# The last sixteen key tiles of a Perceiver layer, dealt out differently over twelve slots

**Profile.** One profiled execution on the slowest core, in us unless ns is written; L12 is line 12 of the kernel. 1 busy time (PEld: TensorE's weight loads), 2 busy tenths in 40 slices (PEclk: granted clock), 3 DMA queues, 4 the chain that ended last, 5 costly groups with the idle time before them and its releaser, 6 DMA issues. The chain is left out here.

```text
span 242.5 us, 3729 instructions
## 1 busy us (share of the span) xinstructions
PE 231.6 (96%) x1010; PEld 165.6 (68%) x1010; DVE 180.9 (75%) x331; ACT 175.8 (73%) x670; POOL 99.8 (41%) x150
## 2 busy tenths in 40 slices
PE   6989999999998999999999999999999888999995
PEld 5756768788886567656656757654366776888884
DVE  0855786699978798586887598798699578886631
ACT  3748998778896998869885766784674566977522
POOL 1000275045000489874648988668993102000000
PEclk9999999999999999999999999999999999999999
DMA  6999800000000000000490000035790930000000
GB/s 186 377 377 352 253 0 0 1 3 1 0 1 3 1 0 1 0 3 0 123 332 0 1 3 0 0 116 188 268 341 9 338 110 3 0 0 0 0 3 22
DMA packets 18724, 20.71 MB, mean 85 GB/s; under 512 B 2048, under 2 KB 17168, under 8 KB 18320
## 3 DMA queue, kind: packets, MB, share of 16 engines
q1 hardware_dynamic: 18560, 20.22, 25.0%
q10 hardware_dynamic: 144, 0.26, 0.3%
HBM read 20.35 MB, written 0.13 MB: 84 GB/s over the span
## 5 line engine op out<-in xcount | busy, mean ns | idle before, releaser
L476 POOL TENSOR_TENSOR p_sum<-p_sum,sT 128x512 f32<-128x512 f32 x50 | 66.4, 1328 | 15.1 <-ACT sT L919 8.9
L658 PE MATMUL bank<-sT,ctx_sb 128*128 128x512 f32 x128 | 57.9, 595 | 0.2 <-ACT sT L919 0.2
L959 ACT ACTIVATE bank<-bank 128x128 f32<-128x128 f32 x192 | 51.4, 270 | 6.8 <-PE bank L547 6.6
L1175 DVE TENSOR_TENSOR bank<-sT,bank 128x512 f32<-128x512 f32 x52 | 36.2, 695 | 9.2 <-ACT sT L905 7.6
L919 ACT ACTIVATE sT<-sT 128x1024 f32<-128x1024 f32 x31 | 33.1, 1072 | 11.2 <-DVE sT L1198 11.1
L658 PEld LDWEIGHTS bank<-sT,ctx_sb 128*128 128x128 f32 x128 | 23.5, 189 | 25.5 <-issue 21.0
L905 ACT ACTIVATE sT<-bank,rk 128x128 f32<-128x128 f32 x120 | 33.5, 383 | 7.4 <-PE bank L547 7.2
L1198 DVE TENSOR_TENSOR sT<-sT,bank 128x1024 f32<-128x1024 f32 x31 | 37.2, 1214 | 0.3 <-issue 0.3
L959 ACT ACTIVATION_READ_ACCUMULATOR bank<-bank 128x1 f32 x192 | 37.1, 193 | 0.0
L545 PE MATMUL bank<-u_hi,ctxT_hi 128*128 128x512 f32 x64 | 27.2, 425 | 1.6 <-DVE sT L1157 1.6
L545 PE MATMUL bank<-wk_hi,ctxT_hi 128*128 128x512 f32 x60 | 28.2, 470 | 0.0
(11 more groups left out here) (177 smaller groups left out, 378.8 us busy)
## 6 DMA issues: line engine op xcount, KB each, us to landing
dww<-in_L_ffn_down_proj SPq DMA_DIRECT2D x2, 1792.0 KB, 9.9
guw<-in_L_ffn_gate_proj SPq DMA_DIRECT2D x4, 672.0 KB, 6.0
guw<-in_L_ffn_up_proj SPq DMA_DIRECT2D x4, 672.0 KB, 7.3
wq_sb<-in_L_xattn_Wq SPq DMA_DIRECT2D x1, 2048.0 KB, 11.1
wo<-in_L_xattn_Wo SPq DMA_DIRECT2D x1, 2048.0 KB, 13.0
ctx_sb<-in_ctx SPq DMA_DIRECT2D x4, 256.0 KB, 4.9
wv<-in_L_xattn_Wv SPq DMA_DIRECT2D x1, 1024.0 KB, 8.5
w_in_sb<-in_L_attn_W_in SPq DMA_DIRECT2D x1, 1024.0 KB, 16.1
```

Of the source, the lines that this page charges most:

```text
L476: ins = nc.gpsimd.tensor_tensor(out=acc[:, :], in0=p[:, 0, :] if t == 1 else acc[:, :], in1=p[:, t, :], op=ALU.add)
L658: nc.tensor.matmul(c_home(g)[:, :], ctx_sb[:, kt, :], sT[g % 2][:, kt, :], start=(kt == 0), stop=(kt == KT - 1)).then_inc(c_done, 1)
L959: last = nc.scalar.activation(kj, kj, ACT.Square, accum_out=ssq[:, g, j, t:t + 1])
L1175: ins = nc.vector.tensor_tensor(out=m_all[:, :] if kt == KT - 1 else m_bank[:, :], in0=sT[g % 2][:, kt, :], in1=sT[g % 2][:, 0, :] if kt = ...
```

**Old kernel.**

| | before |
|---|---|
| median of 3 runs | 243.7 us (243.39 to 245.24) |
| profiled execution, its own time | 244.19 us |
| span of its trace | 242.5 us |
| TensorE (PE) busy | 231.6 us (96%) |
| VectorE (DVE) busy | 180.9 us (75%) |
| ScalarE (ACT) busy | 175.8 us (73%) |
| GpSimd (POOL) busy | 99.8 us (41%) |

**Reference program.**

```python
k = (encoder_hidden_states @ Wk).reshape(B, Skv, H, D)
q = rmsnorm(q, gq)
k = rmsnorm(k, gk)
scores = jnp.einsum('bqhd,bkhd->bhqk', q, k) * scale
attn = jax.nn.softmax(scores, axis=-1)
out = jnp.einsum('bhqk,bkhd->bqhd', attn, v)
```

**Patch.** Slots 16 to 23 keep two key tiles each. Slots 24 to 35 had 2, 1, 1, 2, 1, 1, 2, 1, 1, 2, 1, 1 key tiles; now slots 24 to 31 have one each and slots 32 to 35 two each. The number of tiles, their order, and the slot of the last one stay. Slots 24 and 27 and 30 lose a tile; slots 32, 34 and 35 gain one.

```diff
     V_SLOT = (39, 43, 54)
-    K_LATE = (2,) * UNITS + (2, 1, 1) * 4
+    K_LATE = (2,) * UNITS + (1,) * UNITS + (2,) * 4
     FIRST_AT = (10, 17, 26, 37)
```

**Forecast.** The prediction took TensorE to bound the kernel where the change acts, so only its waits move the end. It summed its terms to 0.1 to 1.1 us longer, likeliest 0.4, predicting 244.1 us, range 243.2 to 245.2.

**Effect.** The edit hardly moved the run time (+0.36%).

| | before | after |
|---|---|---|
| median (20 runs each) | 243.73 us (243.39 to 245.24) | 244.59 us (244.21 to 246.24) |
| profiled execution, its own time | 244.19 us | 244.82 us |
| span of its trace | 242.5 us | 243.1 us |
| TensorE (PE) busy | 231.6 us | 232.9 us |
| VectorE (DVE) busy | 180.9 us | 181.8 us |

The ratio is 1.0036, with a 95% interval of 1.0022 to 1.005: the change costs 0.86 us by the medians.

The account below looks back on a forecast made before the run.

Parts of the forecast that it names:

- the first: Slots 24 to 27: TensorE's wait for VectorE's scaling in slot 27 grows by 0.1 to 0.6 us.
- the third term: Slots 32 to 35: ScalarE, with three more tiles to square, barely fits; 0 to 0.5 us of new TensorE waits.
- the second: Slots 28 to 31: one more short TensorE wait of 0.2 us is likely, and no more.
- the wait named: Slot 27: a score tile waits 1.2 us for VectorE to scale the tile three before; growth of 0.1 to 0.6 us.
- the step that failed: Slots 28 to 31: TensorE needs about 7.1 us for two slots, VectorE about 6.6, so only 0.2 us more wait.

**Why the time rose by 0.9 us, and what the forecast had right and wrong.**

The change moves three key tiles from slots 24, 27 and 30 to slots 32, 34 and 35 and removes no work. It made the kernel slower, 243.73 to 244.59 us (ratio 1.0036, 1.0022 to 1.005). The main cause: in the lightened slots TensorE runs ahead of VectorE, stands still, and must make the moved tiles later all the same. Measured on TensorE's timeline between the same two points (the transposes of the maximum in slot 24 and in slot 40), the kernel needs 63.92 us in place of 63.04; slots 24 to 31 hold 0.63 of the 0.88 us. The largest single piece is a stall of 0.4 us in slot 29, where a score tile waits until VectorE has scaled the tile three before it. The other 0.25 us lie in slots 31 to 40, where the moved tiles give ScalarE more to square.

- **Direction and mechanism were right.** The forecast said that TensorE bounds the stretch, that the end moves only by TensorE's waits, and that these grow, since TensorE comes 0.7 us sooner to points that VectorE sets. The trace has +0.88 us in slots 24 to 39 and no drift behind them. Forecast 244.1 us, range 243.2 to 245.2; measured 244.59.
- **The sum was added low.** Its three terms (0.1 to 0.6, 0.2, 0 to 0.5 us) make 0.3 to 1.3 us, with a middle of 0.8; the forecast wrote 0.1 to 1.1, likeliest 0.4. Added up as they stand, they come within 0.1 us of the measured 0.86, partly by luck, for the first and the third term fell low in their ranges and the second was half of what it had to be.
- **Slots 24 to 27 were sized well, but the wait named did not grow.** Forecast: the 1.2 us wait of TensorE in slot 27 grows by 0.1 to 0.6 us. Measured: 0.19 us for the piece, while that wait fell from 1.19 to 0.90 us. TensorE comes a tile (0.68 us) sooner, VectorE about 0.5 us sooner, because it no longer waits 0.58 us for ScalarE in slot 25. A new wait in slot 25, for the maximum of the tokens (0.65 us from start to start in place of 0.23), takes a part of the old one in slot 27. The sum holds all the same, because in both kernels the piece ends where VectorE releases TensorE in slot 27: the tile's 0.68 us less VectorE's 0.49 is 0.19.
- **Slots 28 to 31 were sized at half.** Forecast: one more wait of 0.2 us, from 7.1 us of TensorE's work for two slots against 6.6 of VectorE's. Measured: 0.41 us in slot 29 (0.44 by the gaps between starts) and 0.03 behind it. That is the step that failed: a mean load per two slots was used where single events decide. The mean was off as well: with no stall TensorE takes 7.53 us for these two slots. 7.1 is what six tiles of 0.68 us and one set of context products of 3.03 us give, and it leaves out that behind each such set the second matmul comes 0.63 us after the first in place of 0.23. VectorE takes 6.5 us where nothing holds it. By these means TensorE is the slower by 1.0 us and would not wait at all. What decides is that VectorE has, in slot 26, two small steps of the key norms that hold it for 0.79 us, and a wait of 0.87 us for ScalarE ahead of them. The kernel before has both too, but there VectorE releases the tile of slot 29 0.49 us before TensorE comes to it; counted from slot 24, the change brings TensorE there 1.2 us sooner and VectorE only 0.45. That the steps decide it is shown by a run: with them moved from slot 26 to slot 28 and all else as changed, the stall was gone, the time from slot 24 to slot 40 fell from 63.92 to 63.49 us and the kernel's from 244.59 to 244.15 us. The same move in the kernel before did nothing (63.04 and 63.08 us, ratio 1.0006), for there TensorE gets to this place after VectorE. With slot 27 given its second key tile back the stall was gone as well.
- **Slots 32 to 35: the size was right, the path only in part.** Forecast: 0 to 0.5 us, because ScalarE, with 17.5 us of work against TensorE's 17.8, barely keeps up. Measured: 0.25 us from slot 31 to slot 40, and 0.22 us with the late slots changed alone. TensorE does wait for a bank to be squared, in slot 34: 0.13 us in the changed kernel, 0.43 with the late slots changed alone. Another 0.19 us come by a way that the forecast did not have: ScalarE's backlog holds VectorE (its waits for ScalarE's scaling rose from 2.4 to 4.1 us between 104 and 127 us), and VectorE holds TensorE in slot 39, 0.44 us in place of 0.25. With the slots 27 and 35 at the counts that they had before (two and one) and all else as changed, that wait was 0.22 us again; with slot 35 at two and slot 32 at one it was 0.44, as in the changed kernel. So the load of slot 35 makes it; the way over VectorE is read from the traces. The 17.8 us leave out the same 0.4 us behind each set of context products.
- **What the forecast did not count: the second tile in slot 32 fills a wait.** TensorE needs the maximum of the tokens in slot 33, before the transposes that spread it. With two key tiles in slot 32 these come at most 0.3 us late, and slots 31 to 35 together lose 0.20 to 0.23 us over their own work in the four kernels that have two tiles in each of slots 32 to 34, whichever of the two waits (for the maximum, or for the squares) takes them. With slot 27 given its tile back and slot 32 left with one, TensorE stopped there for 0.6 us, these slots lost 0.54 us, and the time stayed at 244.77 us although the stall of slot 29 was gone. With the tile taken from slot 35 in place of slot 32 the time was 243.94 us (ratio 1.0015, 1.000 to 1.003), and 63.33 us in place of 63.81 from slot 24 to slot 40. With slots 24 to 31 changed alone, and the three tiles made before slot 24, slots 24 to 29 lost 0.43 us, the transposes of slot 33 came 0.81 us late, and nothing was lost behind them.

What stays open: slots 35 to 37 gain 0.14 us, 0.10 of it because the context products of slot 35 take 3.03 us in place of 3.13, and no run took that apart. Why slots 31 to 35 lose the same 0.2 us in four kernels was not tested either; ScalarE's work there, which is alike in all four, may set it.

**What to carry to other kernels.**

When filler work for the bounding engine is dealt out over slots, look slot by slot for the events that another engine must finish first, and put the filler right ahead of those; taking it from a slot where the bounding engine arrives with a few tenths of a microsecond to spare turns into a stall, and the work comes back later at full price. A mean of each engine's load per slot hides this: add up the other engine's chain up to the very release, with its small steps (here 0.79 us of them were enough for a stall of 0.44). When one part of a change is undone by moving work, the place that pays for it must be chosen with the same care, or a new stall hides the gain. And before a piece that got shorter is booked as a gain, look at the piece behind it: here 0.31 us gained before one wait were lost again at the next.

**What the runs showed of the hardware.**

The trace showed a TensorE stall shorter than it was: in slot 29 0.18 us of idle time for a gap of 0.56 us between starts that are 0.23 us apart when nothing holds them, and the matmul behind the first comes 0.1 us late as well (0.34 us), so the loss is 0.44 us. Behind every set of context products (eight rows in 3.03 us) the second matmul starts 0.63 us after the first in place of 0.23, in the traces before and after, with no wait named; the reason is not shown. And a stretch of sixteen slots, 63 us long, came out at 63.04 and 63.08 us in the traces of two kernels that differ only in the place of two small steps, and its first piece, where four kernels have the same work, at 8.71, 8.71, 8.72 and 8.72 us. So losses of 0.2 us could be placed that the timed runs, with intervals of 0.14% (0.34 us) or more on either side, don't resolve.
